# Attention output and its projection in half-precision parts: two banks for weighted values, three buffers of weights, an output of two strips

## The chip, the cores and the metric

The kernel runs on one core of one Trainium2 chip. The core has five engines that run at once, each through its own list of instructions in order: TensorE (PE, matrix products into the eight banks of PSUM), VectorE (DVE), ScalarE (ACT), GpSimd (POOL) and SyncE (SP, here the queue that issues all DMAs). They wait for each other by semaphores only. The metric is the device time of one execution in microseconds (us), as the median of several runs.

## The reference, cut to what matters

Input and output are 4 images of 256 channels and 64x64 pixels. A group norm and a layer norm come first. Three branches of attention (dilation r = 1, 2, 3) follow, whose results go through one 1x1 product with the other branches, then a layer norm and an MLP with a depthwise 3x3 convolution. Of that the change touches the attention branches:

```python
def _atrous_attn(q, k, v, num_heads, r):           # 8 heads of 32 channels
    kp = _unfold3(k, r).reshape(B, num_heads, hd, 9, H, W)      # the 3x3 neighbours at distance r
    attn = softmax(einsum('bnchw,bnckhw->bnkhw', qh, kp) * hd ** -0.5, axis=2)
    vp = _unfold3(v, r).reshape(B, num_heads, hd, 9, H, W)
    out = einsum('bnkhw,bnckhw->bnchw', attn, vp)
def _window_attn(x_bhwc, qkv_w, proj_w, proj_b, num_heads, r):
    qkv = _conv1x1(xc, qkv_w)
    out = _atrous_attn(qkv[:, :C], qkv[:, C:2 * C], qkv[:, 2 * C:], num_heads, r)
    return einsum('bhwc,oc->bhwo', out, proj_w) + proj_b
...
cat = concatenate([xc1, t1, t2, t3, pool], axis=1)
tr = relu(_bn(_conv1x1(cat, tc_trans_w) + tc_trans_b, ...))
```

The kernel multiplies each branch's `proj_w` with its part of `tc_trans_w` once at the start (`comp_w`), so that one product per branch takes the attention output to its share of `tr`, which is added to `acc`.

## The kernel before

The four images are a loop. In an image come the norms (`front`), the attention loop, a layer norm and the MLP (`walk_mlp`); the change touches the attention loop and a few instructions of the setup.

**Blocks and strips.** A block is 8x8 query pixels (64) of one dilation with the 10x10 keys that they see (100). Two heads are taken at once (`PAIRS` = 4 pairs, 128 query columns a pair). A strip is a row of 8 blocks (9 at r=3). There are 8 strips of r=1 (0 to 7), 8 of r=2 (8 to 15) and 9 of r=3 (16 to 24), 209 blocks in all (`NB`).

**Tasks.** `make` forms queries ("q", two tasks a strip, 50), keys ("k", 48), values ("v", 48) and projections ("p", two a strip, 50) in banks 2 and 3, taken in turn. `make_tasks` puts each task behind a block: those of the first `FIRST_CHUNKS` rows of chunks come ahead of the loop (`BEFORE`), the next strip's queries go to a strip's first two blocks, and keys and values to the blocks that are left, at least `MADE_AHEAD` blocks ahead of their first reader. The two projections of a strip are made in one pass, `PROJECT_AT` = 5 blocks into the next strip. Task k or v or q is made by PE from fp16 high and low parts (three products, six matmuls of 512 columns, or twelve of 256), then ACT writes its high part and DVE its low part. The projection alone is a product in fp32: two matmuls, which the chip runs as four instructions.

**One pass of the loop** (pass n), with the short names that are used below:

- PE: SC(n), scores of block n (`scores`, line 793); MT(n-1), transpose of the maxima (`turn_max`, 799); in one pass of a strip PJ, both projections (`make`, 837); WV(n-4), weighted values (`weigh`, 820), in bank 6; TO(n-5), the fp32 transpose of the normalised output (`turn_out`, 827), in bank 7; ST(n-2), scores transposed (`scores_t`, 807 and 810); MK, the pass's task (`make`, 852 or 843).
- DVE: maximum of block n (`take_max`, 1148); LOW, low part of the task of pass n-1 (`low_part`, 1170, 1174, 1178); ADD, the projection added to `acc` (`add`, 1187); NM(n-4), a reciprocal and two multiplications (`normalise`, 1153 and 1158).
- ACT: HI, high part of the task of pass n-1 (`high_part`, 1371, 1377, 1382); CM(n-1), the transposed maxima into the queries (`copy_max`, 1346); CO(n-5), the transposed output into the strip `attn` (`copy_out`, 1359); EX(n-2), the exponential twice, as fp16 and as fp32 (`exps`, 1339 and 1340).
- POOL: the low part of the weights (`low_weights`, 656) and the keys gathered for block n+5 (`gather`, 644 and 647).
- SP: stores of value parts (`values_out`, 489), query parts set apart (`queries_apart`, 504 and 510; 16 DMAs a strip), values fetched for block n+4 (`values_in`, 523).

Everything on an engine stands in this order, whatever is ready first. WV(n-4) waits for NM(n-5), since both use bank 6. MT(n-1) waits for the maximum of block n-1, CM for MT, CO for TO, LOW for HI, HI and ADD for the task made.

## Time and profile before

| | us |
|---|---|
| median of 3 runs | 5125.49 (5123.87 to 5133.22) |
| the profiled execution's own time | 5126.97 |
| its span | 5125.1 |
| PE busy in the span | 4209.8 (82%) |
| DVE busy | 3592.9 (70%) |
| ACT busy | 3025.4 (59%) |
| POOL busy | 2767.7 (54%) |

The span is what the profiler saw of that one execution. Busy is the time in which an engine ran something; matmuls overlap, so that PE's figure is too high by their tails, and where PE's own work is counted below it goes by the distance from one start to the next. Idle time stands with the instruction that ended it and with what released it. The granted clock is the share of TensorE's full clock (2.4 GHz).

### The profile page before, as it was taken

Reading aid. Unit: us, or ns where it says so; the run is one execution under the profiler, and the core shown is the slowest. Engines: PE = TensorE matmul, PEld = TensorE weight load, DVE = VectorE, ACT = ScalarE, POOL = GpSimd, SP = SyncE. Lnnn points to the kernel's source line nnn. Section 1 sums busy time; section 2 is a strip of 40 time slices with the busy share of each in tenths; the row PEclk is TensorE's granted clock in tenths of the full one; section 3 lists DMA queues with packets and bytes.
Section 4 is the critical chain, followed back from the end, with each engine's and each line's share of the span. In section 5 each row is a group of like instructions: output and inputs, shape, how many; then the busy total and the mean of one; then the engine's idle time right before and its main releaser. Section 6 shows DMA issues by size and latency. Waiting matters only on the chain.

```text
span 5125.1 us, 113469 instructions
## 1 busy us (share of the span) xinstructions
PE 4209.8 (82%) x35192; PEld 2519.8 (49%) x35192; DVE 3592.9 (70%) x7339; ACT 3025.4 (59%) x5852; POOL 2767.7 (54%) x3621
## 2 busy tenths in 40 slices
PE   3989988699588988879958898877986898887897
PEld 2456666344236666534424666653432466664343
DVE  4567766599657776569955776657994577665898
ACT  0268878455227887745523787874551488786454
POOL 0046768366206676746611666774660266676565
PEclk6999999899799999989979999998997999999898
DMA  3044433000104443310011444330001244432000
GB/s 148 1 91 92 94 84 80 35 25 25 56 13 93 95 92 84 70 38 25 25 47 27 93 92 95 82 85 12 25 25 47 44 91 93 92 83 70 20 25 22
DMA packets 474525, 312.17 MB, mean 61 GB/s; under 512 B 264965, under 2 KB 453377, under 8 KB 470529
## 3 DMA queue, kind: packets, MB, share of 16 engines
q1 hardware_dynamic: 473984, 305.53, 23.8%
q8 instruction: 271, 4.44, 0.4%
q14 instruction: 270, 2.20, 0.1%
HBM read 147.92 MB, written 74.07 MB: 43 GB/s over the span
## 4 chain that ended last, share of the span: by engine, by line
PE 49%; DVE 14%; issue 14%; ACT 13%; POOL 4%; SPq 2%; DMA 2%; DVEq 0%; ACTq 0%; POOLq 0%
PE bank L950 7%; PE bank L963 6%; PE bank L837 6%; PE bank L934 5%; PE bank L852 4%; DVE bank L1268 4%; PE bank L820 3%; ACT keys L1377 3%; ACT work L1340 2%; PE bank L759 2%; DVE keys L1170 2%; ACT work L1339 2%; PE bank L778 2%; PE bank L764 2%; PE bank L774 2%
## 5 line engine op out<-in xcount | busy, mean ns | idle before, releaser
L656 POOL TENSOR_TENSOR work<-work 100x512 f16<-100x512 f32 x836 | 966.0, 1156 | 760.8 <-ACT work L1340 463.4
L1268 DVE SCALAR_TENSOR_TENSOR bank<-keys,dw_w,bank 128x512 f32<-128x512 f32 (+2 forms) x1696 | 1175.3, 704 | 100.5 <-PE bank L950 47.6
L1148 DVE TENSOR_REDUCE mx<-bank 128x4 bf16<-128x400 f32 x836 | 480.4, 575 | 299.3 <-PE bank L793 284.6
L852 PE MATMUL bank<-n,qkv_w 128*128 128x512 f16 x2352 | 581.1, 384 | 68.4 <-DVE n L1142 40.6
L820 PE MATMUL bank<-work 100*128 100x65 f16 x10032 | 447.3, 193 | 227.5 <-DVE work L1158 159.0
L950 PE MATMUL bank<-keys,room 128*128 128x512 f16 (+1 forms) x2304 | 545.8, 383 | 12.5 <-POOL keys L595 12.1
L820 PEld LDWEIGHTS bank<-work 100*128 100x128 f16 x10032 | 381.2, 97 | 343.8 <-issue 278.8
L963 PE MATMUL bank<-room,keys 128*128 128x512 f16 (+2 forms) x1728 | 411.1, 379 | 158.2 <-POOL room L602 151.8
L1339 ACT ACTIVATE work<-bank 100x512 f16<-100x512 f32 x836 | 495.7, 593 | 26.6 <-PE bank L810 18.2
L1158 DVE TENSOR_TENSOR work<-bank,rec 64x128 f32<-64x128 f32 x1672 | 483.1, 289 | 40.4
L1346 ACT ACTIVATE room<-bank 4x512 f16<-4x512 bf16 x836 | 493.4, 590 | 20.2
L1340 ACT ACTIVATE work<-bank 100x512 f32<-100x512 f32 x836 | 497.8, 595 | 0.0
L644 POOL COPY work<-keys 128x400 f16<-128x400 f16 x836 | 443.9, 531 | 96.5 <-DVE keys L1170 96.5
L1463 ACT ACTIVATE room<-bank,hvec 128x512 f16<-128x512 f32 (+2 forms) x288 | 184.3, 640 | 470.9 <-DVE bank L1268 465.2
L1359 ACT ACTIVATE work<-bank 128x128 f32<-128x128 f32 (+2 forms) x836 | 248.6, 297 | 357.0 <-PE bank L827 331.8
L837 PE MATMUL bank<-work,comp_w 128*128 128x512 f32 x800 | 396.1, 629 | 60.3 <-DVE work L1174 35.5
L647 POOL COPY work<-keys 64x400 f16<-64x400 f16 x836 | 443.3, 530 | 0.0
L602 POOL TENSOR_TENSOR room<-room 128x512 f16<-128x512 f32 (+2 forms) x288 | 302.2, 1050 | 252.4 <-ACT room L1464 252.3
L934 PE MATMUL bank<-n,work 128*128 (+1 forms) x1536 | 408.0, 406 | 20.8 <-DVE n L1225 20.8
L950 PEld LDWEIGHTS bank<-keys,room 128*128 128x128 f16 x2304 | 227.8, 99 | 294.7 <-issue 18.3
L678 POOL MEMSET room<- 128x9216 f32 x4 | 31.1, 7778 | 621.6 <-PE bank L778 621.6
L1170 DVE TENSOR_TENSOR keys<-bank,keys 64x512 f16<-64x512 f32 x384 | 265.8, 692 | 122.8 <-ACT keys L1377 118.5
(151 smaller groups left out, 7905.3 us busy)
## 6 DMA issues: line engine op xcount, KB each, us to landing
work<-vimg SPq DMA_DIRECT2D x836, 101.6 KB
vimg<-work SPq DMA_DIRECT2D x384, 130.0 KB, 2.6
room<-work SPq DMA_DIRECT2D x512, 64.0 KB, 2.1
room<-work SPq DMA_DIRECT2D x288, 72.0 KB, 2.1
g<-x_dram SPq DMA_DIRECT2D x8, 2048.0 KB, 10.3
room<-work SPq DMA_DIRECT2D x512, 32.0 KB, 2.0
room<-x_dram SPq DMA_DIRECT2D x56, 256.0 KB, 3.0
out_dram<-room SPq DMA_DIRECT2D x56, 256.0 KB, 2.2
```

Of the source, the lines that this page charges most:

```text
L656: nc.gpsimd.tensor_tensor(ph[n % 2][:, 1], pb[n % 2], ph[n % 2][:, 0], ALU.subtract).then_inc(weights_low, 1)
L820: last = mm(bank[6][:, j * 65:(j + 1) * 65], ph[n % 2][:, s0, j * P:(j + 1) * P], vb[n % NV][:, s1, j, :], start=(m == 0), stop=(m == 2))
L837: last = mm(to[:, :], comp_w[:, task.r - 1, hp, task.part * P:(task.part + 1) * P], attn[:, hp].rearrange("p r w -> p (r w)"), start=(hp = ...
L852: last = mm(to[:, :], qkv_w[:, s0, task.r - 1, k, col:col + P], n1[:, s1, k, y:y + (QB - 1) * r + 1:r, :], start=(m == 0), stop=(m == 5))
L934: last = mm(bank[3 + m % 2][:, :], c1_w[:, s0, k, j * P:(j + 1) * P], n1[:, s1, k, bass.ds(s * CH_ROWS + m // HT * CH_ROWS, CH_ROWS), :], ...
L950: last = mm(tap_bank[j][:, k0 * W:k1 * W], diag[:, j, k, s0, :], hb16[j % 2][:, s1, k0:k1, k:k + W], start=(i + k == 0), stop=(i == 2 and ...
L963: last = mm(bank[5 + t][:, k0 * W:k1 * W], c2_w[:, s0, j, t * P:(t + 1) * P], h2h[m % 2][:, s1, k0 * W:k1 * W], start=(j == 0 and i == 0), ...
L1158: last = v.tensor_tensor(an[q, n % 2], o_[q, :, HD * hp:HD * hp + HD], rec[q, n % 2, :].unsqueeze(2).to_broadcast([NQ, PAIRS, HD]), ALU.mult)
L1268: last = v.scalar_tensor_tensor(sums, win, dw_w[:, m, k:k + 1], sums, ALU.mult, ALU.add)
L1339: fn(ph[n % 2][:, 0], bank[4 + n % 2][0:NK, :], ACT.Exp, scale=HD ** -0.5)
L1340: fn(pb[n % 2], bank[4 + n % 2][0:NK, :], ACT.Exp, scale=HD ** -0.5).then_inc(exp_done, 1)
L1346: fn(qe[blk.strip.index % 2][MAXROW:MAXROW + PAIRS, :, blk.turn, :], bank[n % 2][MAXROW:MAXROW + PAIRS, 448:448 + P // 2].bitcast(BF16).un ...
```

## The change

The output of a block is kept as two fp16 parts, high and low, as queries, keys and values are, and the projection becomes three products of parts: six fp16 matmuls of 512 columns in place of two fp32 ones. For that

- `comp_w` is split once at the start,
- a new DVE operation `low_out` (LO below) subtracts the high part, which ACT's CO writes, from the transposed output in PSUM; it waits for CO,
- WV and TO use banks 6 and 7 in turn, the weighted values and the transpose of one block in the same bank; WV(n-5) waits for LO(n-7) and no longer for NM,
- WV is one pass later (n-5) and the last of the shared work in PE's pass, and TO(n-6) is the second, ahead of MT,
- the exponentials and their low parts have three buffers instead of two,
- the output has room for two strips, and the projections stand in passes 6 and 7 of the next strip, one each,
- `FIRST_CHUNKS` is 4 and `MADE_AHEAD` 5, so 18 tasks instead of 14 stand ahead of the loop, and every strip of r=1 and 2 holds q q k v k v p p (the first k v in place of p p),
- room set aside for DMA descriptors is smaller, which makes room for the buffers.

```diff
-FIRST_CHUNKS = 3
-MADE_AHEAD = 6
+FIRST_CHUNKS = 4
+MADE_AHEAD = 5
-PROJECT_AT = 5
+PROJECT_AT = 6
...
-        taken |= {st.first, st.first + 1} | ({st.first + PROJECT_AT} if st.index else set())
+        taken |= {st.first, st.first + 1} | ({st.first + PROJECT_AT + t for t in range(CT)} if st.index else set())
...
-        comp_w = sb("comp_w", [P, 3, 2, C])
+        comp_w = sb("comp_w", [P, 2, 3, 2, C], F16)
...
+        pv_out = [bank[6 + i][:, 0:PAIRS * 65] for i in range(2)]
+        turned = [bank[6 + i][:, 320:320 + P] for i in range(2)]
...
             def low_weights(b, n):
                 pool.wait_ge(exp_done, nth(b, n + 1))
-                pool.wait_ge(pv_ready, nth(b, max(n - 1, 0)))
+                pool.wait_ge(pv_ready, nth(b, max(n - 2, 0)))
-                nc.gpsimd.tensor_tensor(ph[n % 2][:, 1], pb[n % 2], ph[n % 2][:, 0], ALU.subtract).then_inc(weights_low, 1)
+                nc.gpsimd.tensor_tensor(ph[n % 3][:, 1], pb[n % 3], ph[n % 3][:, 0], ALU.subtract).then_inc(weights_low, 1)
...
             def weigh(b, n):
-                pe.wait_ge(norm_done, nth(b, n))
+                pe.wait_ge(at_low, nth(b, max(n - 1, 0)))
-                        last = mm(bank[6][:, j * 65:(j + 1) * 65], ph[n % 2][:, s0, j * P:(j + 1) * P], vb[n % NV][:, s1, j, :],
+                        last = mm(pv_out[n % 2][:, j * 65:(j + 1) * 65], ph[n % 3][:, s0, j * P:(j + 1) * P], vb[n % NV][:, s1, j, :],
...
             def turn_out(b, n):
                 pe.wait_ge(norm_done, nth(b, n + 1))
-                pe.wait_ge(at_copied, nth(b, n))
-                nc.tensor.transpose(bank[7][:, 0:P], an[:, n % 2].rearrange("p j c -> p (j c)"), ident).then_inc(at_ready, 1)
+                nc.tensor.transpose(turned[n % 2], an[:, n % 2].rearrange("p j c -> p (j c)"), ident).then_inc(at_ready, 1)
...
                 if task.kind == "p":
-                    pe.wait_ge(at_copied, nth(b, STRIPS[task.at].blocks[-1].index + 1))
-                    for hp in range(2):
-                        last = mm(to[:, :], comp_w[:, task.r - 1, hp, task.part * P:(task.part + 1) * P],
-                                  attn[:, hp].rearrange("p r w -> p (r w)"), start=(hp == 0), stop=(hp == 1))
+                    pe.wait_ge(at_low, nth(b, STRIPS[task.at].blocks[-1].index + 1))
+                    for m, (s0, s1, hp) in enumerate(terms):
+                        last = mm(to[:, :], comp_w[:, s0, task.r - 1, hp, task.part * P:(task.part + 1) * P],
+                                  attn[task.at % 2][:, s1, hp].rearrange("p r w -> p (r w)"), start=(m == 0), stop=(m == 5))
...
-                for n in range(NB + 5):
+                for n in range(NB + 6):
                     if n < NB:
                         scores(b, BLOCKS[n])
+                    if 0 <= n - 6 < NB:
+                        turn_out(b, n - 6)
                     if 0 <= n - 1 < NB:
                         turn_max(b, n - 1)
                     if n in PROJECT_BY_BLOCK:
-                        for t in range(CT):
-                            make(b, FIND["p", 0, PROJECT_BY_BLOCK[n], t])
-                    if 0 <= n - 4 < NB:
-                        weigh(b, n - 4)
-                    if 0 <= n - 5 < NB:
-                        turn_out(b, n - 5)
+                        make(b, FIND["p", 0, *PROJECT_BY_BLOCK[n]])
                     if 0 <= n - 2 < NB:
                         scores_t(b, BLOCKS[n - 2])
+                    if 0 <= n - 5 < NB:
+                        weigh(b, n - 5)
...
             for i in range(3):
-                v.tensor_copy(comp_w[:, i].rearrange("p e c -> p (e c)"), bank[i][:, :])
+                last = v.tensor_copy(comp_w[:, 0, i].rearrange("p e c -> p (e c)"), bank[i][:, :])
+            link(last)
+            for i in range(3):
+                v.tensor_tensor(comp_w[:, 1, i].rearrange("p e c -> p (e c)"), bank[i][:, :], comp_w[:, 0, i].rearrange("p e c -> p (e c)"), ALU.subtract)
...
+            def low_out(b, blk):
+                dve.wait_ge(at_copied, nth(b, blk.index + 1))
+                v.tensor_tensor(in_strip(blk, 1), turned_out(blk), in_strip(blk, 0), ALU.subtract).then_inc(at_low, 1)
...
                     if n in PROJECT_BY_BLOCK:
-                        for t in range(CT):
-                            add(b, FIND["p", 0, PROJECT_BY_BLOCK[n], t])
-                    if 0 <= n - 4 < NB:
-                        normalise(b, n - 4)
+                        add(b, FIND["p", 0, *PROJECT_BY_BLOCK[n]])
+                    if 0 <= n - 6 < NB:
+                        low_out(b, BLOCKS[n - 6])
+                    if 0 <= n - 5 < NB:
+                        normalise(b, n - 5)
...
             def exps(b, n):
-                act.wait_ge(pv_ready, nth(b, max(n - 1, 0)))
+                act.wait_ge(pv_ready, nth(b, max(n - 2, 0)))
...
             def copy_out(b, blk):
-                if blk.turn == 0 and st_.index:
+                if blk.turn == 0 and st_.index > 1:
-                        task = FIND["p", 0, st_.index - 1, t]
+                        task = FIND["p", 0, st_.index - 2, t]
-                fn(attn[:, :, :, a:blk.col + (QB - 1) * st_.r + 1:st_.r],
-                   bank[7][:, 0:P].rearrange("p (e y x) -> p e y x", e=2, y=QB)[:, :, :, blk.skip:], ACT.Copy).then_inc(at_copied, 1)
+                fn(in_strip(blk, 0), turned_out(blk), ACT.Copy).then_inc(at_copied, 1)
...
-                    if 0 <= n - 5 < NB:
-                        copy_out(b, BLOCKS[n - 5])
+                    if 0 <= n - 6 < NB:
+                        copy_out(b, BLOCKS[n - 6])
...
-    nc = bacc.Bacc("TRN2", target_bir_lowering=False, num_devices=1)
+    nc = bacc.Bacc("TRN2", target_bir_lowering=False, num_devices=1, dynamic_dma_scratch_size=2048)
```

PE, one pass in the middle of the program, before: L793 is SC, L799 MT, L820 WV, L827 TO, L807 and L810 ST.

```order
L793 MATMUL bank<-work,room 128x100 [waits mt_copied,kb_in]
L793 MATMUL bank<-work,room 128x100 x3
L799 MATMUL bank<-identb,mx 128x128 [waits max_done]
L820 MATMUL bank<-work 128x65 [waits norm_done,vb_in2,weights_low]
L820 MATMUL bank<-work 128x65 x11
L827 MATMUL bank<-matc,work 128x128 [waits at_copied,norm_done]
L807 MATMUL bank<-room,work 100x128 [waits exp_done]
L807 MATMUL bank<-room,work 100x128 x3
L810 MATMUL bank<-room,work 100x128 [waits mt_copied]
L810 MATMUL bank<-room,work 100x128 x3
```

PE, a pass of the changed kernel: L804 is SC, L837 TO, L810 MT, L818 and L821 ST, L831 WV.

```order
L804 MATMUL bank<-work,room 128x100 [waits mt_copied,kb_in]
L804 MATMUL bank<-work,room 128x100 x3
L837 MATMUL bank<-matc,work 128x128 [waits norm_done]
L810 MATMUL bank<-identb,mx 128x128 [waits max_done]
L818 MATMUL bank<-room,work 100x128 [waits exp_done]
L818 MATMUL bank<-room,work 100x128 x3
L821 MATMUL bank<-room,work 100x128 [waits mt_copied]
L821 MATMUL bank<-room,work 100x128 x3
L831 MATMUL bank<-work 128x65 [waits at_low,vb_in1,weights_low]
L831 MATMUL bank<-work 128x65 x11
```

The wait for NM has gone from WV and stays with TO, which has moved from behind WV to ahead of MT.

DVE, a pass behind a key task, before: L1148 is the maximum, L1170 LOW, L1153 and L1158 NM.

```order
L1148 TENSOR_REDUCE mx<-bank 128x4 [waits mt_ready,s_ready]
L1165 REGISTER_ALU
L1170 TENSOR_TENSOR keys<-bank,keys 64x8x64 [waits halved]
L1170 TENSOR_TENSOR keys<-bank,keys 64x8x64
L1153 RECIPROCAL rec<-bank 128x4 [waits pv_ready]
L1158 TENSOR_TENSOR work<-bank,rec 64x128 [waits at_ready,rec_done]
L1158 TENSOR_TENSOR work<-bank,rec 64x128
```

DVE, such a pass of the changed kernel: L1160 is the maximum, L1187 LOW, L1177 LO, L1165 and L1170 NM.

```order
L1160 TENSOR_REDUCE mx<-bank 128x4 [waits mt_ready,s_ready]
L1182 REGISTER_ALU
L1187 TENSOR_TENSOR keys<-bank,keys 64x8x64 [waits halved]
L1187 TENSOR_TENSOR keys<-bank,keys 64x8x64
L1177 TENSOR_TENSOR work<-bank,work 128x16x8 [waits at_copied]
L1165 RECIPROCAL rec<-bank 128x4 [waits pv_ready]
L1170 TENSOR_TENSOR work<-bank,rec 64x128 [waits at_ready,rec_done]
L1170 TENSOR_TENSOR work<-bank,rec 64x128
```

LO stands between LOW and NM, and waits for ACT. ACT's order in a pass (HI, CM, CO, EX) is the same, with CO of block n-6 instead of n-5.

## Rows read from the trace of the kernel before

**Rows 1.** Windows of image one; PE, PEld, DVE, ACT, POOL busy, clock, DMA share, GB/s:
```profile
254.80:283.30 28.50, 21.39 (x121) 11.64 (x122) 12.20 (x25) 11.19 (x19) 4.68 (x10) 0.93 0.42 79
283.30:305.10 21.80, 17.83 (x207) 12.77 (x205) 15.67 (x33) 18.25 (x35) 10.37 (x15) 1.00 0.37 80
305.10:691.30 386.20, 341.32 (x4062) 248.50 (x4063) 270.07 (x704) 301.28 (x634) 249.71 (x360) 0.99 0.41 93
691.30:898.10 206.80, 174.99 (x2310) 128.82 (x2309) 140.36 (x403) 170.42 (x382) 167.40 (x239) 0.99 0.36 81
898.10:915.10 17.00, 12.09 (x106) 6.89 (x104) 5.23 (x20) 7.16 (x17) 5.41 (x5) 0.80 0.00 1
```

**Rows 2.** Timeline behind a key task: start us, us, engine, line, operation, count, [idle]:
```profile
604.06 1.46 PE L852 MATMUL bank<-n,qkv_w 128*128 128x512 f16 x6
...
605.35 0.35 PE L793 MATMUL bank<-work,room 96*128 96x100 f16 x4
...
605.55 1.21 ACT L1377 ACTIVATE keys<-bank 64x512 f16<-64x512 f32 x2
...
605.60 0.53 PE L820 MATMUL bank<-work 100*128 100x65 f16 x12
...
605.96 0.30 PE L827 MATMUL bank<-matc,work 128*128 128x128 f32 x1
...
606.11 0.39 PE L807 MATMUL bank<-room,work 128*100 128x128 f16 x4
...
606.33 0.39 PE L810 MATMUL bank<-room,work 128*100 128x128 f16 x4
...
606.80 1.40 DVE L1170 TENSOR_TENSOR keys<-bank,keys 64x512 f16<-64x512 f32 x2 [0.48 <-ACT keys L1377]
...
608.23 0.18 DVE L1153 RECIPROCAL rec<-bank 128x4 f32<-128x4 f32 x1
...
609.18 0.53 PE L820 MATMUL bank<-work 100*128 100x65 f16 x12 [0.92 <-DVE work L1158]
```

**Rows 3.** Groups by line: count | busy us, mean ns | idle before, releasers:
```profile
L820 PE MATMUL bank<-work 100*128 100x65 f16 x10032 | 447.3, 193 | 227.5 <-DVE work L1158 159.0 <-POOL work L656 67.8
...
L1158 DVE TENSOR_TENSOR work<-bank,rec 64x128 f32<-64x128 f32 x1672 | 483.1, 289 | 40.4
...
L1174 DVE TENSOR_TENSOR work<-bank,work 128x256 f16<-128x256 f32 x384 | 145.5, 422 | 61.0 <-ACT work L1371 55.5
```

**Rows 4.** Timeline of one strip's projection in strip 21:
```profile
823.45 3.67 PE L837 MATMUL bank<-work,comp_w 128*128 128x512 f32 x8
...
825.44 0.69 DVE L1187 TENSOR_TENSOR g<-bank,g 128x512 f32<-128x512 f32 x1 [1.34 <-PE bank L837]
```

**Rows 5.** Timeline of strip 21, a query task and passes without a task:
```profile
815.04 0.78 ACT L1382 ACTIVATE work<-bank 128x192 f16<-128x192 f32 x3 [0.25 <-PE bank L852]
...
820.15 0.53 PE L820 MATMUL bank<-work 100*128 100x65 f16 x12 [0.62 <-DVE work L1158]
...
820.25 0.59 ACT L1346 ACTIVATE room<-bank 4x512 f16<-4x512 bf16 x1
...
820.71 0.18 DVE L1153 RECIPROCAL rec<-bank 128x4 f32<-128x4 f32 x1
...
820.86 0.28 ACT L1359 ACTIVATE work<-bank 128x80 f32<-128x80 f32 x1
...
820.88 0.39 PE L810 MATMUL bank<-room,work 128*100 128x128 f16 x4
...
821.30 0.60 ACT L1339 ACTIVATE work<-bank 100x512 f16<-100x512 f32 x1 [0.16 <-PE bank L810]
...
822.41 0.59 ACT L1346 ACTIVATE room<-bank 4x512 f16<-4x512 bf16 x1
```

**Rows 6.** Timeline, ACT's copies of value parts that wait for a store:
```profile
309.95 0.60 ACT L1371 ACTIVATE work<-bank 128x512 f16<-128x512 f32 x1 [4.37 <-DMA vimg<-work]
...
679.67 0.60 ACT L1371 ACTIVATE work<-bank 128x512 f16<-128x512 f32 x1 [8.32 <-DMA vimg<-work]
```

More of the change, by code:

```diff
@@ L163 @@
 BEFORE_N = len(BEFORE)
-PROJECT_BY_BLOCK = {st.first + PROJECT_AT: st.index - 1 for st in STRIPS[1:]}
+PROJECT_BY_BLOCK = {st.first + PROJECT_AT + t: (st.index - 1, t) for st in STRIPS[1:] for t in range(CT)}
 for _n in range(NB):
     if _n in PROJECT_BY_BLOCK:
-        ALL += [Task("p", STRIPS[PROJECT_BY_BLOCK[_n]].r, PROJECT_BY_BLOCK[_n], t) for t in range(CT)]
+        ALL.append(Task("p", STRIPS[PROJECT_BY_BLOCK[_n][0]].r, *PROJECT_BY_BLOCK[_n]))
         BY_BLOCK.setdefault(_n, [])
@@ L277, in build @@
         o += 2 * 2 * VROW
-        pb = [work[0:NK, o + i * 512:o + (i + 1) * 512] for i in range(2)]
-        o += 2 * 512
-        ph = [work[0:NK, o + i * 512:o + (i + 1) * 512].bitcast(F16).rearrange("p (s n) -> p s n", s=2) for i in range(2)]
-        o += 2 * 512
+        pb = [work[0:NK, o + i * 512:o + (i + 1) * 512] for i in range(3)]
+        o += 3 * 512
+        ph = [work[0:NK, o + i * 512:o + (i + 1) * 512].bitcast(F16).rearrange("p (s n) -> p s n", s=2) for i in range(3)]
+        o += 3 * 512
         an = work[:, o:o + 2 * PAIRS * HD].rearrange("p (i j c) -> p i j c", i=2, j=PAIRS)
         o += 2 * PAIRS * HD
-        attn = work[:, o:o + 2 * CHUNK].rearrange("p (a r w) -> p a r w", a=2, r=CH_ROWS)
-        o += 2 * CHUNK
+        attn = [work[:, o + i * 2 * CHUNK:o + (i + 1) * 2 * CHUNK].bitcast(F16).rearrange("p (s a r w) -> p s a r w", s=2, a=2, r=CH_ROWS) for i in range(2)]
+        o += 2 * 2 * CHUNK
         KBW = PAIRS * NK // 2
@@ L436, in query_views, with in_strip, turned_out @@
             return out
+        def in_strip(blk, s):
+            st_ = blk.strip
+            return attn[st_.index % 2][:, s, :, :, blk.col + blk.skip * st_.r:blk.col + (QB - 1) * st_.r + 1:st_.r]
+        def turned_out(blk):
+            return turned[blk.index % 2].rearrange("p (e y x) -> p e y x", e=2, y=QB)[:, :, :, blk.skip:]
         def walk_mlp(eng, b, strip):
@@ L995, in _ @@
         def _(dve):
-            for q in (stats, g_ready, pool_done, tb3_done, rs_done, n_done, n1_high, n1_done, acc_init, *freed, max_done,
+            for q in (at_low, stats, g_ready, pool_done, tb3_done, rs_done, n_done, n1_high, n1_done, acc_init, *freed, max_done,
                       rec_done, norm_done, tap_done, res_done, fin_done, rs2_done,
@@ L1150, in normalise @@
             def normalise(b, n):
-                o_ = bank[6][:, 0:PAIRS * 65].rearrange("p (j c) -> p j c", j=PAIRS)
+                o_ = pv_out[n % 2].rearrange("p (j c) -> p j c", j=PAIRS)
                 dve.wait_ge(pv_ready, nth(b, n + 1))
@@ L1196, in attention @@
                     low_part(b, task)
-                for n in range(NB + 5):
+                for n in range(NB + 6):
                     if n < NB:
@@ L1337, in exps @@
                 act.wait_ge(st_ready, nth(b, n + 1))
-                act.wait_ge(pv_ready, nth(b, max(n - 1, 0)))
-                fn(ph[n % 2][:, 0], bank[4 + n % 2][0:NK, :], ACT.Exp, scale=HD ** -0.5)
-                fn(pb[n % 2], bank[4 + n % 2][0:NK, :], ACT.Exp, scale=HD ** -0.5).then_inc(exp_done, 1)
+                act.wait_ge(pv_ready, nth(b, max(n - 2, 0)))
+                fn(ph[n % 3][:, 0], bank[4 + n % 2][0:NK, :], ACT.Exp, scale=HD ** -0.5)
+                fn(pb[n % 3], bank[4 + n % 2][0:NK, :], ACT.Exp, scale=HD ** -0.5).then_inc(exp_done, 1)
             def copy_max(b, blk):
@@ L1392, in attention @@
                     high_part(b, task)
-                for n in range(NB + 5):
+                for n in range(NB + 6):
                     for task in BY_BLOCK.get(n - 1, []):
```

7 lines of the change are left out of this document (3 added, 4 removed).

## The prediction, made before the changed kernel had run

> **What bounds the kernel now.** I read the busy shares by stage first, then the timeline of two blocks, then the idle time by line. Four images run one after another, so image one is worked out and taken four times. Its attention loop takes 21.8 us for strip 0, 386.2 us for strips 1 to 15, 206.8 us for strips 16 to 24, and 17.0 us to drain [rows 1]: the reader should see that PE is busy 82 to 88% in the strips, ACT 78 to 84%, DVE 68 to 72%, and POOL 81% in the last nine strips. No engine is full, so the rhythm is set partly by waits from engine to engine. The timeline of a pass behind a key task [rows 2] shows which. ACT starts HI at 605.55 (1.49 after MK started), DVE starts LOW at 606.80, NM at 608.23, and PE, ready long before, starts WV only at 609.18. Unstalled, PE's pass with a task is: MK 1.29 (604.06 to 605.35), SC and MT 0.25, WV 0.36, TO 0.15, the first four of ST 0.22 and as much again for the second four, 2.5 us in all. By line, PE stands idle 227.5 us before WV, 159.0 of them behind NM [rows 3].
>
> **The projection (PJ).** Eight fp32 pieces of two tasks take 3.67 us with the tail of the last [rows 4]; the first add starts 1.99 after the first of them, of which four pieces are 1.71 and 0.28 is the way to DVE. Six fp16 products of the same 512 columns take what MK takes, 1.29. So PE's own work falls by 0.42 us for each of 50 tasks, 21 us an image. Whether that is a gain depends on what PE waits for.
>
> **The new ring of waits.** TO(n-6) now stands behind SC(n) and ahead of MT(n-1); LO(n-6) stands on DVE ahead of NM(n-5). In every pass this closes a ring: TO(n-6), then MT(n-1) behind it on PE, then CM(n-1), then CO(n-6) behind it on ACT, then LO(n-6), then NM(n-5) behind it on DVE, then TO(n-5) of the next pass. The second bank doesn't open it: it frees WV from NM, but the transpose that needs NM is ahead of all of PE's other work. The links:
> - TO to MT: 0.15 (605.96 to 606.11 [rows 2]).
> - MT to CM: not seen bare, since ACT is always late for it. The last matmul of ST starts 0.17 into its four, and EX starts 0.42 after the first [rows 5], so 0.25.
> - CM to CO: 0.61 (820.25 to 820.86 [rows 5]).
> - CO: 0.28 (0.35 where nine columns of blocks are written whole), and 0.04 to DVE (HI ends 606.76, LOW starts 606.80 [rows 2]).
> - LO: not in the kernel before. 128 elements; NM's 64 rows of 128 elements take 0.289, a 128x256 subtraction from PSUM takes 0.42 [rows 3]. The bounds are 0.18 (the reciprocal of four elements [rows 5]) and 0.42; I take 0.29, the row with the same 128 elements, and 0.04 to the next.
> - NM to PE: 0.94 (0.95 from 608.23 to 609.18 [rows 2]).
> Sum 2.60 us, 2.65 where r=3. With LO at its bounds it is 2.49 to 2.73. It is the least period of every pass, whatever PE has to do. A pass with a task was 2.5 on PE; a pass without any is left to ACT before: CM 0.61, some 0.2 until EX starts, and EX 1.11 to the next CM (821.30 to 822.41 [rows 5]), 1.9 in all.
>
> **Passes that are longer.** MK starts 1.01 after TO (MT 0.06, ST 0.44, WV 0.36, TO 0.15) and is made 1.49 later, so HI starts 0.10 before the next TO.
> - Behind a query task HI (one copy of 512 columns at r=1, 0.61 as each half of a key's; three copies at r=3, 0.78 [rows 5]) ends 0.51 to 0.69 after TO, where CM could start at 0.40. So the first of the two passes is 2.71 to 2.94; the second is not moved, since the longer first one gives the time back.
> - Behind a key task: HI 1.21 and 0.04, LOW 1.43 (606.80 to 608.23), LO 0.33, NM 0.94, less 0.10: 3.84. Before it was 3.58 (605.60 to 609.18 [rows 2]); the difference is LO.
> - Behind a value task nothing is added, because the passes before these are long.
> - With a projection: PJ starts 0.21 after TO, is made 1.49 later, ADD takes 0.69 [rows 4], LO 0.33, NM 0.94: 3.67. There are two of these a strip, where one pass held both before.
>
> **The sum for an image.**
> - Strips of r=1 hold q q k v k v p p. Their passes: 3 times 2.60, 2.71, twice 3.84, twice 3.67 = 25.5; r=2 the same and 0.1 more. Strip 0 stays 21.8, and strip 1 keeps the 4.4 us that a value task's copy waits for its store (the first row of [rows 6]). 21.8 + 29.9 + 14 times 25.55 = 409.4. The 8.3 us of the second row go, since value tasks no longer stand four in a row. Before: 21.8 + 386.2 = 408.0. Difference +1.4.
> - Strips 19 to 23 hold q q, four empty, p p, empty: 5 times 2.65, 2.94, 2.67, twice 3.67 = 26.2; five of them 131.0. Strip 24: 25.9. Strips 16 to 18 have two or three key passes more, of 3.84 for 2.65, one of them with a projection (4.5): 28.5, 29.4, 28.6. Sum 243.4. Before 206.8 to the start of the last pass, and 1.9 for that pass: 208.7. Difference +34.7.
> - FIRST_CHUNKS puts four more tasks ahead of the loop. Fourteen take 28.5 there [rows 1], 2.03 each, since one waits for the copies of the one before: +8.1. That they leave the loop is in the lines above.
> - The drain has one pass more (1.9) and LO (0.3), and its projection is 1.3 shorter: +1.
> Together +45.2 us an image, +181 in four, and some 2 us once for three more subtractions of 512 columns at the start. The profiled execution took 5126.97 us, 1.5 above the median of the runs: 5127 + 183 - 1.5 = 5308 us.
>
> **Edits at nothing.** The third buffer of weights and the later WV loosen what was not late: POOL's subtraction has a pass more, and POOL's two copies and subtraction (2.2 us) fit in 2.6. SP waits for WV(n-3), now in pass n+2 instead of n+1, with the DMAs of query and value parts queued behind it; the values it fetches are for pass n+9 and the queries for the strip after, so nothing on PE waits, unless SP falls over four passes back. EX now waits for WV(n-3) of its own pass: that is ready 1.2 after TO, as late as CO lets EX start. DVE gets 836 more operations of 0.29, 242 us, on an engine 68% busy.
>
> Here a rule of the Trainium skill speaks the other way (Perfetto Trace Analysis, Optimizing Tensor Performance, Matmuls): independent matmul groups should rotate through PSUM banks, so that the evacuation of one overlaps the next group's matmuls. By that rule the waits for NM would go. The row of 159.0 us agrees that they are there to be had [rows 3]; that PE reaches the transpose before the next group is what I hold against it. The time by the rule is the first rival's.
>
> **Rivals.**
> - *The two banks do what they are for* (not slower): NM runs beside PE's work. Then PE gets 4 times 21 = 86 us and the 159.0 us back, and pays 32 for the tasks ahead of the loop: 5125 - 86 - 159 + 32 = 4912 us. For it: WV no longer waits for NM. Against it: TO does, from the same place. 4%.
> - *CM is not in the ring*, because ACT gets to it early or MT is answered sooner. Then the least period is WV to NM 0.56 (820.15 to 820.71 [rows 5]), NM 0.94, and TO to WV 0.66 = 2.16. Passes with a task fall to PE's 2.5, empty ones to 2.16: about 6 us an image less in strips 1 to 15 and 15 us less behind them, 84 in four images: 5224 us. Against it: MT is behind TO, and CO behind CM, in the instruction order. 10%.
> - *The clock falls.* With 1.1 us idle in most passes of r=3, PE may be granted 1.2 GHz instead of 2.4. In the drain, with PE 71% busy, the granted clock was 0.80 [rows 1]. A task's matmuls would take 1.3 us more in the 45 passes that have one: at half the time and 1.1 us each, 25 us an image, 5408 us. For it: PE's share falls from 85% to some 65% there. Against it: no pause is longer than 1.4 us. 10%.
> - *It comes out even.* The sum is zero where the least period is 2.60 - 0.22 = 2.38 in all 209 passes (183 over 836). 3%.
> The forecast has 73%.
>
> **How the numbers follow.** Inside the forecast, LO's bounds are -0.11 and +0.13 on 836 passes, -92 and +109 us, the stall of strip 1 may go (-18), the rest is some 30 us: likeliest 5240 to 5365. With most of the second rival below and of the third above, the range is 5215 to 5385. A measurement of this kernel can tell 0.2%, 10 us, from no change. Slower 0.92, same 0.03, faster 0.05.
>
> **What would show it.** Right: the period of empty passes in strips 19 to 23 is 2.6 to 2.7 us where it was 1.9; PE's idle time stands before the fp32 transposes, behind the normalising multiplications, and almost none before the weighted values; DVE's new subtraction waits for ACT's copy in nearly every pass; strips 2 to 15 take what they took. Wrong: empty passes under 2.3 us; or the transposes not waiting; or MT answered by CM later than 0.25 with ACT idle; or PE waiting in the first pass of a strip for queries, or before WV for fetched values, which would be SP's delay; or a granted clock well under 1 in the loop.

## The result, and the profile of the changed kernel

The changed kernel takes 5304.46 us (median of 4 runs, 5301.69 to 5306.83) where the kernel before takes 5127.57 (now four runs, 5123.87 to 5133.22): a ratio of 1.0344, with a 95% interval of 1.0326 to 1.0362. It is 3.4% slower; 5308 had been forecast. The profiled execution took 5303.14 us with a span of 5301.3, so 44.0 us more per image than the 5126.97 of before. All medians here are of fast runs; one of the four runs of the kernel with the scores issued four times took 8803 us and is left out.

The windows of image one of the changed kernel, to be laid beside [rows 1]: ahead of the loop, strip 0, strips 1 to 15, strips 16 to 24 in two pieces, the drain. A strip's window begins, as in [rows 1], where PE starts the scores of its first block, and the window of strips 16 to 24 ends where PE starts the scores of the last block. Columns are stretch, length, busy time of PE, PEld, DVE, ACT, POOL, then the granted clock.

```profile
257.70:295.10 37.40, 27.44 (x156) 15.05 (x157) 16.54 (x34) 14.71 (x25) 4.68 (x10) 0.93 0.38 74
295.10:316.60 21.50, 17.38 (x193) 12.14 (x192) 14.91 (x31) 17.76 (x33) 10.36 (x15) 1.00 0.39 87
316.60:688.50 371.90, 313.19 (x4021) 232.66 (x4019) 289.86 (x803) 297.86 (x621) 249.92 (x360) 1.00 0.39 91
688.50:775.00 86.50, 72.34 (x940) 54.10 (x937) 67.49 (x197) 71.39 (x153) 59.81 (x85) 1.00 0.40 93
775.00:938.60 163.60, 128.01 (x1478) 96.40 (x1477) 97.22 (x300) 108.91 (x237) 109.25 (x154) 0.79 0.27 62
938.60:960.10 21.50, 14.04 (x128) 9.46 (x124) 8.70 (x32) 7.93 (x17) 4.62 (x4) 0.60 0.00 1
```

Ahead of the loop 8.9 us more, strip 0 0.3 less, strips 1 to 15 14.3 less (371.9 for 386.2), strips 16 to 24 43.3 more (86.5 + 163.6 for 206.8), the drain 4.5 more: 42.1 us, and the start of the program is 2.9 later once; the other images differ by a few us from image one. The fifth row holds something new: the granted clock is 0.79 in the last strips (0.86 over strips 16 to 24 as a whole), where it was 0.99.

Where the engines wait, by line, in the changed kernel (count, busy us and mean ns, idle before and its releaser). L837 is the transpose of output (TO), L831 the weighted values (WV), L1177 the new low part (LO), L1364 and L1357 ACT's CM and first exponential; they answer to [rows 3]:

```profile
L837 PE MATMUL bank<-matc,work 128*128 128x128 f32 x836 | 279.0, 334 | 464.3 <-DVE work L1170 463.7
L831 PE MATMUL bank<-work 100*128 100x65 f16 x10032 | 475.3, 199 | 0.0
L1177 DVE TENSOR_TENSOR work<-bank,work 128x128 f16<-128x128 f32 (+2 forms) x836 | 268.7, 321 | 235.0 <-ACT work L1376 217.4
L1364 ACT ACTIVATE room<-bank 4x512 f16<-4x512 bf16 x836 | 493.4, 590 | 190.1 <-PE bank L810 154.0
L1357 ACT ACTIVATE work<-bank 100x512 f16<-100x512 f32 x836 | 499.0, 597 | 316.8 <-PE bank L831 316.5
```

The 227.5 us that PE waited before WV are gone to 0.0; 464.3 stand before TO instead, all behind the normalisation (L1170). The wait has not been removed but moved to a place where more of PE's work stands behind it.

The links of the ring, in a pass at full clock (timeline of the changed kernel; start, duration, [idle before]). L810 is MT, L1376 CO, L1165 the reciprocal that begins NM, L804 SC:

```profile
367.57 0.59 DVE L1170 TENSOR_TENSOR work<-bank,rec 64x128 f32<-64x128 f32 x2
...
368.22 0.33 PE L837 MATMUL bank<-matc,work 128*128 128x128 f32 x1 [0.72 <-DVE work L1170]
368.38 0.22 PE L810 MATMUL bank<-identb,mx 128*128 128x128 bf16 x1
...
368.63 0.59 ACT L1364 ACTIVATE room<-bank 4x512 f16<-4x512 bf16 x1
...
369.25 0.28 ACT L1376 ACTIVATE work<-bank 128x128 f16<-128x128 f32 x1
...
369.56 0.29 DVE L1177 TENSOR_TENSOR work<-bank,work 128x128 f16<-128x128 f32 x1 [0.79 <-ACT work L1376]
369.77 0.17 DVE L1165 RECIPROCAL rec<-bank 128x4 f32<-128x4 f32 x1
369.97 0.59 DVE L1170 TENSOR_TENSOR work<-bank,rec 64x128 f32<-64x128 f32 x2
...
370.55 0.35 PE L804 MATMUL bank<-work,room 96*128 96x100 f16 x4
370.73 0.29 PE L837 MATMUL bank<-matc,work 128*128 128x128 f32 x1
```

TO to MT .16, to CM .25, to CO .62, to LO .31, to the reciprocal .21, to the multiplications .20. From there to a TO that waits for it is .65 (367.57 to 368.22, one pass earlier). Sum 2.40. This pass takes 2.51, because SC behind the task is at 370.55: PE's own work is the longer way.

### The profile page after: what moved, and what is told of

Read it like the earlier page. It is cut to its first block, busy times and chain, and to the rows that moved or that the text cites. A ratio compares the mean times of both kernels' runs of the same rounds, so it can differ in the third digit from the quotient of the medians.

```text
span 5301.3 us, 114241 instructions
## 1 busy us (share of the span) xinstructions
PE 4235.4 (80%) x35592; PEld 2567.7 (48%) x35592; DVE 3802.6 (72%) x8178; ACT 3066.9 (58%) x5852; POOL 2774.7 (52%) x3621
## 4 chain that ended last, share of the span: by engine, by line
PE 54%; DVE 21%; issue 12%; ACT 8%; DMA 2%; POOL 2%; SPq 1%; DVEq 1%; ACTq 0%; POOLq 0%
PE bank L959 7%; PE bank L862 7%; PE bank L972 6%; PE bank L847 6%; PE bank L943 5%; DVE work L1170 4%; PE bank L837 4%; DVE bank L1286 4%; DVE keys L1187 3%; PE bank L831 3%; ACT keys L1393 2%; PE bank L770 2%; DVE g L1204 2%; PE bank L789 2%; PE bank L785 2%
## 5 line engine op out<-in xcount | busy, mean ns | idle before, releaser
L1357 ACT ACTIVATE work<-bank 100x512 f16<-100x512 f32 x836 | 499.0, 597 | 316.8 <-PE bank L831 316.5
L837 PE MATMUL bank<-matc,work 128*128 128x128 f32 x836 | 279.0, 334 | 464.3 <-DVE work L1170 463.7
L1364 ACT ACTIVATE room<-bank 4x512 f16<-4x512 bf16 x836 | 493.4, 590 | 190.1 <-PE bank L810 154.0
L1160 DVE TENSOR_REDUCE mx<-bank 128x4 bf16<-128x400 f32 x836 | 480.4, 575 | 110.7 <-PE bank L804 92.6
L972 PE MATMUL bank<-room,keys 128*128 128x512 f16 (+2 forms) x1728 | 427.3, 390 | 157.0 <-POOL room L613 149.9
L1170 DVE TENSOR_TENSOR work<-bank,rec 64x128 f32<-64x128 f32 x1672 | 482.8, 289 | 44.1 <-DVE rec L1165 1.0
L831 PE MATMUL bank<-work 100*128 100x65 f16 x10032 | 475.3, 199 | 0.0
L1177 DVE TENSOR_TENSOR work<-bank,work 128x128 f16<-128x128 f32 (+2 forms) x836 | 268.7, 321 | 235.0 <-ACT work L1376 217.4
L831 PEld LDWEIGHTS bank<-work 100*128 100x128 f16 x10032 | 418.8, 101 | 0.7
L943 PE MATMUL bank<-n,work 128*128 (+1 forms) x1536 | 395.5, 396 | 20.8 <-DVE n L1243 20.8
L837 PEld LDWEIGHTS bank<-matc,work 128*128 128x128 f32 x836 | 119.9, 143 | 559.0 <-DVE work L1170 557.9
L1187 DVE TENSOR_TENSOR keys<-bank,keys 64x512 f16<-64x512 f32 x384 | 265.7, 692 | 140.7 <-ACT keys L1393 138.0
```

The costliest lines, as they stand in the source:

```text
L831: last = mm(pv_out[n % 2][:, j * 65:(j + 1) * 65], ph[n % 3][:, s0, j * P:(j + 1) * P], vb[n % NV][:, s1, j, :], start=(m == 0), stop=(m = ...
L837: nc.tensor.transpose(turned[n % 2], an[:, n % 2].rearrange("p j c -> p (j c)"), ident).then_inc(at_ready, 1)
L943: last = mm(bank[3 + m % 2][:, :], c1_w[:, s0, k, j * P:(j + 1) * P], n1[:, s1, k, bass.ds(s * CH_ROWS + m // HT * CH_ROWS, CH_ROWS), :], ...
L972: last = mm(bank[5 + t][:, k0 * W:k1 * W], c2_w[:, s0, j, t * P:(t + 1) * P], h2h[m % 2][:, s1, k0 * W:k1 * W], start=(j == 0 and i == 0), ...
L1170: last = v.tensor_tensor(an[q, n % 2], o_[q, :, HD * hp:HD * hp + HD], rec[q, n % 2, :].unsqueeze(2).to_broadcast([NQ, PAIRS, HD]), ALU.mult)
L1357: fn(ph[n % 3][:, 0], bank[4 + n % 2][0:NK, :], ACT.Exp, scale=HD ** -0.5)
```

## The experiments

Each is the changed kernel with one edit, except the fourth, which starts from the kernel before. Times of strips are those of image one, from where PE starts on a strip's first block to where it starts on the next one's. The kernel before was timed beside each group of them at 5127 to 5130 us, so that runs of different groups can be compared.

**The low part behind the normalisation.** DVE's order in a pass is turned, so that LO is no longer between CO and NM:

```diff
-low_out(b, BLOCKS[n - 6])
 normalise(b, n - 5)
+low_out(b, BLOCKS[n - 6])
```

> The changed kernel with one edit on DVE: the low part of the output, LO(n-6), stands behind NM(n-5) instead of ahead of it. The ring theory: NM no longer follows MT, CM, CO and LO, so the least period is WV to NM 0.57, NM to PE 0.97, TO to WV 0.66 = 2.2 us instead of 2.5; passes with a query or value task fall to PE's own 2.5, a pass behind a key task from 3.75 to 3.54, one with a projection from 3.40 to 3.2. Some 0.85 us a strip in strips 1 to 15 and 2 us a strip behind them: about 25 us an image, 5200 us. The rival, that the changed kernel is slower by the work that was added (836 more operations of 0.3 us on DVE, the drain and the tasks ahead of the loop) and not by where it stands: no change, 5300 us.

Measured: 5184.08 us, ratio 1.0113 (1.0097 to 1.013). That is 120 us less than the changed kernel, two thirds of the loss. Not all of it is the ring alone: strips 1 to 15, at a clock of 1.00 in both, take 363.3 us in image one instead of 371.9, and strips 16 to 24 take 225.0 instead of 250.1, but at a clock of 0.95 instead of 0.86. Its groups for LO and TO:

```profile
L1177 DVE TENSOR_TENSOR work<-bank,work 128x128 f16<-128x128 f32 (+2 forms) x836 | 271.6, 325 | 28.0 <-ACT work L1376 2.3
L837 PE MATMUL bank<-matc,work 128*128 128x128 f32 x836 | 269.0, 322 | 381.0 <-DVE work L1170 380.6
```

LO waits for CO 2.3 us in the whole run, where it waited 217.4: the link is cut. TO still waits 381.0, since the way from WV through NM to TO is left. The passes with a projection did not become shorter, as I had expected: at r=1 the second stayed at 3.40 and the first rose to 3.59. In the changed kernel WV starts at 363.39 in such a pass, and the .57 from it to the reciprocal ends at 363.96, where the way through LO ends too, so that a second way was as long.

**The transpose of output behind the scores' transposes.** One line moves on PE:

```diff
-turn_out(b, n - 6)
 turn_max(b, n - 1)
 ...
 scores_t(b, BLOCKS[n - 2])
+turn_out(b, n - 6)
 weigh(b, n - 5)
```

> The changed kernel with one edit on PE: TO(n-6) stands behind ST(n-2) and just ahead of WV(n-5), instead of ahead of MT(n-1). The ring theory: MT and CM no longer follow TO, the ring is TO, CO, LO, NM: 0.34 + 0.31 + 0.21 + 0.97 = 1.8 us, less than ACT's own 1.9; between a key task and the TO that its low part delays lie almost two passes, so that such a pass falls from 3.75 to about 3.4; PE has PJ and ST to do while NM of the pass before is made, so passes with a projection fall from 3.40 to 2.5 and 2.9. A strip of r=1 falls from 24.7 to 22.1, one of r=3 from 27 to 28 to about 21.5, and the granted clock there comes back to 0.95 or more: 80 us an image, 4980 us (4930 to 5080). The rival, that the added work or the clock by itself makes the kernel slow: 5200 us or more.

Measured: 4930.21 us, ratio 0.9612 (0.9594 to 0.9629): 374 us less than the changed kernel, and 3.9% faster than before. The whole loss, and more, hung on this one place. That includes what the clock costs the changed kernel: strips 16 to 24 take 196.8 us here, at a clock of 1.00. Two passes in a row of this kernel:

```profile
364.36 0.28 PE L837 MATMUL bank<-matc,work 128*128 128x128 f32 x1
364.47 0.53 PE L831 MATMUL bank<-work 100*128 100x65 f16 x12
...
364.84 1.46 PE L862 MATMUL bank<-n,qkv_w 128*128 128x512 f16 x6
...
366.00 0.59 DVE L1170 TENSOR_TENSOR work<-bank,rec 64x128 f32<-64x128 f32 x2
366.14 0.35 PE L804 MATMUL bank<-work,room 96*128 96x100 f16 x4
366.32 0.22 PE L810 MATMUL bank<-identb,mx 128*128 128x128 bf16 x1
366.38 0.39 PE L818 MATMUL bank<-room,work 128*100 128x128 f16 x4
...
366.83 0.28 PE L837 MATMUL bank<-matc,work 128*128 128x128 f32 x1
```

NM starts its multiplications at 366.00. PE has SC, MT and both halves of ST to do first, and TO, at 366.83, waits for nothing. Passes with a task run at PE's 2.47, strips 2 to 4 take 21.7 to 21.9 us, and passes without a task 1.9 to 2.1. PE waits 156.3 us before TO in the whole run.

**Both moved.** The two edits at once.

> Both edits: LO(n-6) behind NM(n-5) on DVE, TO(n-6) behind ST(n-2) on PE. The ring theory: 0.2 us less than with the second edit alone in each pass behind a key task and in the second with a projection, 0.6 a strip, 15 us an image: 4920 us. The rival: as little as with the first alone, 5200 us or more.

Measured: 4989.08 us, ratio 0.973 (0.9714 to 0.9746), slower than the transpose alone moved. My expectation missed on a wait that I had not looked for. PE in the first pass of this kernel with a projection (L847):

```profile
380.39 0.22 PE L810 MATMUL bank<-identb,mx 128*128 128x128 bf16 x1
381.87 1.46 PE L847 MATMUL bank<-work,comp_w 128*128 128x512 f16 x6 [1.26 <-DVE work L1177]
```

The projection reads the low part of the strip's last block, which is made in the pass just before. With LO behind NM it comes later, and PJ, ahead of ST, holds PE for it: 108.4 us of waits behind L1177 where the kernel with the transpose alone moved has 39.5, and this pass takes 3.9 us where it took 3.05. An edit that helps in a ring that decides (-120) harms once that ring no longer does (+59).

**The parts in the old order.** The kernel before with fp16 parts for the projection alone: one bank for WV, WV(n-4), TO(n-5) and both projections in one pass as before, LO behind NM, and TO waits for the LO of the block before:

```diff
-comp_w = sb("comp_w", [P, 3, 2, C])
+comp_w = sb("comp_w", [P, 2, 3, 2, C], F16)
...
 normalise(b, n - 4)
+low_out(b, BLOCKS[n - 5])
```

> The kernel before with the projection in parts alone: output and projection weights in fp16 parts, six matmuls a task, LO(n-5) behind NM(n-4) on DVE, TO waits for the LO before it; one bank for weighted values, two buffers of weights, an output of one strip, both projections in one pass, FIRST_CHUNKS 3 as before. The ring theory: the order of before has no such ring, so PE's 0.42 us for each of 200 tasks comes back nearly whole, less what LO delays DVE (0.2 us in a pass behind a key task, 90 of them or so in the run's passes where that counts): 5127 - 84 + 20 = 5065 us (5040 to 5110). The rival, that fp16 parts cost more in LO (242 us on DVE) than they give: 5130 us or more.

Measured: 5100.48 us, ratio 0.9945 (0.9929 to 0.9962). The parts themselves bring some 28 us of the 86 that PE's shorter work would give, less than the 62 that I had expected. WV and the projection (L845) in this kernel:

```profile
L828 PE MATMUL bank<-work 100*128 100x65 f16 x10032 | 449.6, 194 | 225.9 <-DVE work L1169 156.5 <-POOL work L664 68.4
L845 PE MATMUL bank<-work,comp_w 128*128 128x512 f16 x1200 | 297.1, 394 | 108.6 <-DVE work L1176 45.7 <-DVE work L1190 31.9 <-DVE keys L1186 31.0
```

The wait for NM is the one of before (159.0 [rows 3]), and 108.6 us of new waits stand before the projection, the largest share of them for the low part (L1176). So what made the changed kernel slower is not the parts but the order, with the tasks moved ahead of the loop (8.9 us an image).

**Scores issued four times.** To see what the clock of 0.79 costs, PE gets work in 49 passes of an image that have no k, v or q task. These are the two projection passes of strip 17, three of strip 18, and all but the query passes of strips 19 to 24:

```diff
-for j in range(PAIRS):
-    last = mm(bk[:, j * NK:(j + 1) * NK], ...)
+for again in range(4 if blk.strip.index > 16 and not BY_BLOCK.get(n) else 1):
+    for j in range(PAIRS):
+        last = mm(bk[:, j * NK:(j + 1) * NK], ...)
```

> The changed kernel, in which the four products of the scores are issued four times (the same values written again) in the passes of strips 18 to 24 that have no block task beside them, so that TensorE has work where it otherwise waits for the centred output. Theory (the granted clock of 0.79 in 775.0 to 938.6 us of image one is what makes strips 19 to 23 take 28 to 30 us where strip 18 takes 24.8; it costs some 20 us per image): the clock of that stretch stays near 1.00, the added products lie in the idle time ahead of the transpose of output, empty passes fall from 3.00 to about 2.5, and the run takes about 5220 us (5200 to 5250). Rival (the clock in the records is a symptom, and the long passes of the last strips are bound by something else, as the query work or transfers): the time stays at 5304 us or, since TensorE has more to do, rises above it.

Measured: 5219.73 us, ratio 1.0175 (1.0152 to 1.0198): with more work the kernel is 85 us faster. The same stretch of image one:

```profile
775.00:938.60 163.60, 136.84 (x2117) 108.46 (x2114) 102.13 (x330) 115.72 (x253) 114.26 (x161) 0.97 0.27 62
```

It holds some of the drain, since this kernel is through with its strips at 916.7. Its strips 16 to 24 alone:

```profile
687.60:916.70 229.10, 199.64 (x2992) 158.00 (x2989) 161.31 (x496) 179.20 (x389) 169.43 (x239) 1.00 0.34 79
```

That is 229.1 us at a clock of 1.00, where the changed kernel takes 250.1 at 0.86: 21 us. Strips 19 to 23 take 24.9, 24.9, 24.9, 24.9 and 24.2 us instead of 26.9, 29.8, 28.1, 29.9 and 28.1, taken here from one strip's first TO to the next one's: 19 of the 21 us. The passes without a task are 2.42 in both kernels while the clock is full, so the padding did not shorten them in another way.

What the lower clock did, in an empty pass of the changed kernel:

```profile
838.81 0.47 PE L837 MATMUL bank<-matc,work 128*128 128x128 f32 x1 [0.57 <-DVE work L1170]
839.08 0.31 PE L810 MATMUL bank<-identb,mx 128*128 128x128 bf16 x1
...
840.04 0.86 PE L831 MATMUL bank<-work 100*128 100x65 f16 x12
840.04 0.33 ACT L1376 ACTIVATE work<-bank 128x80 f16<-128x80 f32 x1
840.40 0.32 DVE L1177 TENSOR_TENSOR work<-bank,work 128x80 f16<-128x80 f32 x1 [1.04 <-ACT work L1376]
...
840.94 0.18 DVE L1165 RECIPROCAL rec<-bank 128x4 f32<-128x4 f32 x1 [0.22 <-PE bank L831]
...
841.80 0.48 PE L837 MATMUL bank<-matc,work 128*128 128x128 f32 x1 [0.57 <-DVE work L1170]
...
845.17 2.77 PE L847 MATMUL bank<-work,comp_w 128*128 128x512 f16 x6
```

At 1.2 GHz another way round is the longest: TO to WV 1.23, WV to the reciprocal .90, NM to TO .86, 2.99 in all. The reciprocal waits .22 for WV, not for LO. At full clock such a pass is 2.42. A first pass with a projection takes 5.55 there instead of 3.40 (844.80 to 850.35 from TO to TO), and its six products last 2.77 us instead of 1.46.

**The projection in the task's place.** From the two kernels with the moved transpose, PJ goes behind WV, into the slot of the tasks, and its addition a pass later:

```diff
-if n in PROJECT_BY_BLOCK:
-    make(b, FIND["p", 0, *PROJECT_BY_BLOCK[n]])
 scores_t(b, BLOCKS[n - 2])
 turn_out(b, n - 6)
 weigh(b, n - 5)
+if n in PROJECT_BY_BLOCK:
+    make(b, FIND["p", 0, *PROJECT_BY_BLOCK[n]])
```

With LO behind NM:

> The version in which the transpose of output stands behind the scores' transposes and the low part stands behind the normalisation, and in which besides the projection's products stand behind the weighted values (in the slot of the block tasks) and their addition is made a pass later. Theory (4989 us instead of 4920 came from the first projection product of a strip, which stood ahead of the weighted values and waited for the low part of the strip's last block; 108 us of its waits are put down to the low part): that wait is gone or under 20 us, the projection pass falls from 3.9 to about 2.5 us, strips take about 21.6 us, and the run takes about 4880 us (4850 to 4920). Rival (the low part behind the normalisation is late for another reason, VectorE's queue itself): the wait moves to the addition or to the transpose of output, and the time stays within 4970 to 5000 us.

With LO ahead of NM:

> The version in which only the transpose of output stands behind the scores' transposes (4930 us) and in which besides the projection's products stand behind the weighted values and their addition is made a pass later; the low part stays ahead of the normalisation. Theory: projection passes lose the addition ahead of the low part (3.05 to about 2.5 us for 25 strips of 4 images, some 30 to 50 us), so 4890 to 4910 us, and behind e7 by the low part's place on the way from the weighted values to the next output (.21 us a pass where that way decides). Rival (TensorE's own work is the bound in these passes, so the place of the products and the addition is free): 4920 to 4940 us, as before.

Measured: 4901.27 us (ratio 0.9559, 0.954 to 0.9577) and 4903.11 (0.9556, 0.9538 to 0.9573). The first gained 88 us over the kernel with both moved, so the projection's wait was what had held that one. The projection and TO in it:

```profile
L847 PE MATMUL bank<-work,comp_w 128*128 128x512 f16 x1200 | 300.3, 388 | 3.4 <-DVE work L1177 3.4
L837 PE MATMUL bank<-matc,work 128*128 128x128 f32 x836 | 250.7, 300 | 95.0 <-DVE work L1170 91.2
```

3.4 us for 108.7. The second gained 27. That LO's place would still be worth something was wrong in the second expectation: the two are equal within their intervals. The place still moves waits: with LO ahead of NM, TO waits 179.5 us instead of 95.0, but WV 0.1 instead of 33.1. In the total they came out even; what makes up the rest was not traced. The two, at 4901 and 4903 us, are the best versions measured, 4.4% faster than before.

**The transpose of output behind the transpose of the maxima.** Back to the changed kernel. This tests the second rival's condition, whether CM is in the ring:

```diff
-turn_out(b, n - 6)
 turn_max(b, n - 1)
+turn_out(b, n - 6)
```

> The changed kernel, in which the transpose of output stands behind the transpose of the maxima instead of ahead of it (one instruction later on TensorE), still ahead of the scores' transposes. Theory (the ring goes through the maxima: transpose of output, transpose of maxima .16, copy of maxima .25, copy of output .62): the copy of the maxima is then made while the transpose of output waits, the ring in empty passes falls from 2.42 (2.53) to some 2.0 (transpose of output to weighted values .5, .56 to the normalisation, .85 to the next transpose), that is .4 to .5 less in some 40 passes of an image; passes behind key tasks (3.75) and with a projection (3.40) stay, and so do the passes with a task of r = 1 and 2 at TensorE's own 2.5. About 16 us an image: 5240 us (5215 to 5270). Rival (the maxima are not in the ring and the transpose itself decides): the empty passes stay at 2.42 to 2.53 and the time at 5304 us.

Measured: 5245.16 us, ratio 1.02 (1.016 to 1.0239), against 5240 expected. At full clock a pass without a task:

```profile
803.02 0.59 ACT L1364 ACTIVATE room<-bank 4x512 f16<-4x512 bf16 x1
803.20 0.33 PE L837 MATMUL bank<-matc,work 128*128 128x128 f32 x1 [0.98 <-DVE work L1170]
803.63 0.33 ACT L1376 ACTIVATE work<-bank 128x80 f16<-128x80 f32 x1
803.81 0.53 PE L831 MATMUL bank<-work 100*128 100x65 f16 x12
...
804.38 0.18 DVE L1165 RECIPROCAL rec<-bank 128x4 f32<-128x4 f32 x1
804.59 0.59 DVE L1170 TENSOR_TENSOR work<-bank,rec 64x128 f32<-64x128 f32 x2
805.24 0.33 PE L837 MATMUL bank<-matc,work 128*128 128x128 f32 x1 [0.66 <-DVE work L1170]
```

CM (L1364) had started before TO did; CO starts .43 behind TO instead of 1.03, and the pass takes 2.04 instead of 2.42: .61 to WV, .57 to the reciprocal, .86 to TO. CM was in the ring. Key passes (3.69 for 3.75) and strips of r=1 (24.4 for 24.6) hardly moved. The granted clock stays 0.79 in 775.0 to 938.6 us of image one. In image three it stayed higher (0.93 over strips 16 to 24 instead of 0.85), and these strips took 232.3 us instead of 244: even the 59 us are the ring's and the clock's together.

**The low part made twice.** The first time into a buffer that nobody reads:

```diff
 dve.wait_ge(at_copied, nth(b, blk.index + 1))
+v.tensor_tensor(spare..., turned_out(blk), in_strip(blk, 0), ALU.subtract)
 v.tensor_tensor(in_strip(blk, 1), turned_out(blk), in_strip(blk, 0), ALU.subtract).then_inc(at_low, 1)
```

> The changed kernel, in which the subtraction that makes the low part of the output is made twice, the first time into a buffer that nobody reads, right behind the wait for the high part: this prices the term of the ring that was not in the kernel before. Theory A (in the ring it costs the distance from its start to the start of the reciprocal behind it, .21 us, though it lasts .31): the ring is .21 longer, passes behind key tasks and with a projection .21 longer, the passes with TensorE's own 2.5 (.10 above the ring) .11 longer: some 34 us an image, 5440 us (5400 to 5470). Theory B (it costs its whole duration of .31 to .37 as the prediction had it, .33): some 52 us an image, 5510 us (5480 to 5550). A rival to both (the place of the low part isn't in the ring): 5304 us.

Measured: 5419.34 us, ratio 1.0549 (1.0513 to 1.0584), 115 more than the changed kernel. Three operations in a row on DVE:

```profile
363.96 0.28 DVE L1178 TENSOR_TENSOR spare<-bank,work 128x128 f16<-128x128 f32 x1
364.16 0.28 DVE L1179 TENSOR_TENSOR work<-bank,work 128x128 f16<-128x128 f32 x1
364.36 0.17 DVE L1166 RECIPROCAL rec<-bank 128x4 f32<-128x4 f32 x1
```

The price in the ring is .20, the distance between starts, and not the .28 that one lasts; B is out. Projection passes grew by .18, full r=3 passes without a task by .20, those at PE's own 2.52 by .09. A's total of 5440 was too high by what key passes did: .11 at r=1 instead of .21, because TO itself comes .09 later there and HI, which does not wait for it, no later (HI started .02 behind TO and now starts .07 ahead of it). The total holds the clock's share too: strips 1 to 15, at 1.00, take 14.1 us more than in the changed kernel, strips 16 to 24 take 17.1 more, at 0.80 instead of 0.86.

## Why the prediction was right, and where it was not

**The ring.** It is there, through the engines that were named. Each cut or lengthened link moved the time: LO taken out -120, LO doubled +115, CM taken out -59, TO behind ST -374. The clock of strips 16 to 24 moved with them and has its part in each figure; strips 1 to 15 of image one, at a clock of 1.00 in every one of these kernels, moved by -8.6, +14.1, -3.7 and -38.2 us, the same way each time. The prediction's reason against the first rival, that "the transpose that needs NM is ahead of all of PE's other work", is what the second experiment tests alone. The rule of the Trainium skill that was weighed there (Perfetto Trace Analysis, Optimizing Tensor Performance, Matmuls: independent groups should rotate through PSUM banks) holds in that kernel: the same two banks give 4930 us, close to the 4912 of the first rival. Two banks allow the overlap; the place of the waiting instruction in PE's list decides if it is had.

**The ring's size was too high.** Two terms: LO cost .21 and not .33 (its duration and .04 were added, where the next operation starts before it ends), and NM to PE is .85 and not .94 (the .94 was read before WV; why TO follows NM sooner than WV did is not shown). So 2.40 instead of 2.60 (2.42 to 2.53 at r=3 for 2.65), and the passes that hold the same links: with a projection 3.40 for 3.67, behind a key task 3.75 for 3.84, behind a query 2.8 to 3.1 for 2.71 to 2.94.

**Strips 1 to 15.** A step that failed: no change was forecast (409.4 for 408.0 with strip 0), and 393.4 was measured, 14.6 less than before. "Strip 0 stays 21.8" held, at 21.5. A strip of r=1 takes 24.6 instead of 25.5: three passes at PE's 2.52 in place of 2.60 (-.2), two projection passes (-.5), two key passes (-.2). Strip 1 takes 25.9 instead of 29.9. The stall in it, which the sum kept at 4.4, fell from the 4.37 of [rows 6] to 1.72, as ACT's timeline of the changed kernel shows:

```profile
319.18 0.60 ACT L1387 ACTIVATE work<-bank 128x512 f16<-128x512 f32 x1 [1.72 <-DMA vimg<-work]
```

**Strips 16 to 24, and the third rival.** +34.7 was forecast and +43.3 measured, but as a sum of two misses. With the clock kept up (the padded kernel) these strips take 229.1 us, so the ring alone costs 22.3; the clock brought the other 21. The prediction held the fall of the clock to be a rival of 10%, at 25 us an image; it happened in these strips, at 21. Against it stood "no pause is longer than 1.4 us". In 775.0 to 938.6 us that was true (PE's longest pause before a product was 1.04) and did not keep the clock up; the one longer pause, 1.72 at 739.3, came while the clock was full, and it stayed full until 788.5. With the clock kept up the kernel takes 5220 us. So 5308 met 5304 by luck: passes that were sized too long, above all by the ring (5308 less 5220), and a clock that the forecast left out (5304 less 5220) came to about the same size, some 85 us each. Its own signs say so too. The waits stand where it put them, but the empty passes are 2.42 to 2.53 and not 2.6 to 2.7, strips 1 to 15 did not take what they took, and a granted clock well under 1 in the loop, which it named as a sign of being wrong, is there.

**Ahead of the loop and the drain.** +8.1 forecast and +8.9 measured. The drain was given +1 and took +4.5: in it too the clock is low (0.60), passes are 2.0 to 3.0 instead of 1.8 to 1.9, and the projection's twelve products last 4.50. The start took 2.9 for "some 2".

**The edits at nothing** cost nothing in the changed kernel: PE waits 0.0 us before WV, and 7.3 before SC, so neither SP nor POOL was late. ACT's first exponential did come to wait 316.5 us for WV, but no instruction of PE waits for that exponential, and ACT is still early for CM (190.1 us idle before it). Once the ring is opened SP is next: of the 56.9 us that PE waits before SC in the 4901 us kernel, 26.3 are for queries that a DMA brings.

## What to carry to other kernels

A second bank takes a wait out of a kernel only if the instruction that still needs the slow result stands behind work that does not; draw the ring through all engines' lists for the new order, and move that instruction before anything else. Size each link of such a ring from start to start, for an operation queued behind another on one engine as well; and when a ring leaves TensorE idle in many short pauses, carry a case with half the clock into the sum as its own term, not as a rival. A total that matches is no proof: lay each stretch beside its own term, with windows that begin at the same block in both kernels. Judge each edit again after the bound has moved: moving the low part behind the normalisation gave 120 us in one order (some of it by the clock), cost 59 in a second and came out even in a third.
